# Pairwise interaction tower: tiles of four pairs by half features, second halves added by DMA, sums in 26 groups a chunk

## The edit

The number of steps stays 195 a chunk, and with it the multiplications on TensorE and on VectorE. For 180 of them the tile changes: it holds four pairs of one left field by 32 of the 64 features (rather than two pairs by 64), and two steps make a unit, the first half's features in `product`, the second's in `product_y`. An adding DMA issued by GpSimd adds `product_y` onto `product` (512 KB; 70 such units in the first chunk, 90 in each later one), and the sum matmuls run once for the unit: 105 units a chunk. The 20 units of the first chunk with `d < 5` are summed without the DMA, by twice the matmuls. ScalarE lays the half features out four times over (`q_half`), in eight copies of 32x512 for each of nine fours of fields a chunk. The sums come in 26 groups of four units (the last has five), six steps late. GpSimd's lookups, before a stream of their own, are now spread between the adding DMAs. Weights have three slots instead of four, `product` ten, `product_y` five; some buffers of the layers share space.

```diff
-GROUP, LAG = 4, 2
+GROUP, LAG = 4, 6
-G_SLOTS, W_SLOTS, T_SLOTS, R_SLOTS = 10, 4, 3, 8
+G_SLOTS, W_SLOTS, T_SLOTS, R_SLOTS, Y_SLOTS, QH_SLOTS = 10, 3, 3, 10, 5, 3
...
+for _d in range(QUADS):
+    FIRST.append(len(STEPS))
+    for _m in range(2 * _d):
+        UNITS.append((len(STEPS), len(STEPS) + 1))
+        STEPS += [("half", _d, _m, 0), ("half", _d, _m, 1)]
+    UNITS.append((len(STEPS),))
+    STEPS.append(("pair", _d, 2 * _d))
+    if _d % 2 == 1:
+        UNITS.append((len(STEPS),))
+        STEPS.append(("own", _d))
...
+def by_dma(c, u):
+
+    return len(UNITS[u]) == 2 and (c > 0 or STEPS[UNITS[u][0]][1] >= 5)
...
+    for c in range(CHUNKS):
+        for u in range(NU):
+            for _ in range(2 if by_dma(c, u) or c > 0 or u > 24 else 1):
+                if waiting and turned[waiting[0][0] * KP + waiting[0][1] - G_SLOTS] < c * NU + u:
+                    LOOKUPS.setdefault((c, u), []).append(waiting.pop(0))
...
         @block.gpsimd
...
+            def add_halves(c, u):
+                s = Y_SLOT[c, u]
+                pool.wait_ge(product_ready, c * NS + UNITS[u][1] + 1)
+                pool.dma_start(product[:, (c * NU + u) % R_SLOTS, :, :], product_y[:, s, :, :], accum_op=ALU.add)\
+                    .then_inc(halves_added[s], 16)
...
             for c in range(CHUNKS):
...
-                for k in range(KP):
-                    lookup(c, k)
+                for u in range(NU):
+                    if by_dma(c, u):
+                        add_halves(c, u)
+                    for row in LOOKUPS.get((c, u), []):
+                        lookup(*row)
 
         @block.scalar
...
+            def lay_halves(c, d):
...
+                for a in range(4):
+                    field = q[64 * (a % 2):64 * (a % 2) + 64, q_place(c, 2 * d + a // 2), :]
+                    for s in range(2):
+                        last = nc.scalar.copy(q_half[EH * a:EH * a + EH, i % QH_SLOTS, s, :],
+                                              field[EH * s:EH * s + EH, :])
+                last.then_inc(halves_ready, 1)
...
         @block.vector
...
+            def product_slot(c, n):
+                u = UNIT_OF[n]
+                i = c * NU + u
+                if n == UNITS[u][0]:
+                    if i >= R_SLOTS:
+                        pc, pu = divmod(i - R_SLOTS, NU)
+                        dve.wait_ge(summed, pc * NG + GROUP_OF[pu] + 1)
+                    return product[:, i % R_SLOTS, :, :]
+                s = Y_SLOT[c, u]
+                if Y_BEFORE[c, u]:
+                    pc, pu = Y_BEFORE[c, u]
+                    if by_dma(pc, pu):
+                        dve.wait_ge(halves_added[s], 16 * Y_READS[pc, pu])
+                    else:
+                        dve.wait_ge(summed, pc * NG + GROUP_OF[pu] + 1)
+                return product_y[:, s, :, :]
...
         @block.tensor
...
+            def sum_features(c, g):
...
+                for u in GROUPS[g]:
+                    summands += [(u, h, product[:, (c * NU + u) % R_SLOTS, h, :]) for h in range(2)]
+                for u in GROUPS[g]:
+                    if by_dma(c, u):
+                        pe.wait_ge(halves_added[Y_SLOT[c, u]], 16 * Y_READS[c, u])
+                    else:
+                        pe.wait_ge(product_ready, c * NS + UNITS[u][-1] + 1)
+                        if len(UNITS[u]) == 2:
+                            summands += [(u, h, product_y[:, Y_SLOT[c, u], h, :]) for h in range(2)]
...
+                    last = nc.tensor.matmul(z_ps[32 * grp:32 * grp + 32, :], weights, tile,
+                                            start=(nth == 0 and grp not in begun),
+                                            stop=((nth == BLOCK - 1 or g == NG - 1) and ends[grp] == i))
...
+                    for g in range(NG):
+                        due = UNITS[GROUPS[g][-1]][-1] + 1 + LAG
+                        if n == due:
+                            sum_features(c, g)
```

More of the change, by code:

```diff
@@ L12 @@
 KP = FIELDS // 2
[L16 to L23, removed]
-GROUP, LAG = 4, 2
-ZT = 64
-NZ = -(-2 * NS // ZT)
-LAST_Z = 2 * NS // ZT * ZT
+QUADS = FIELDS // 4
+EH = E // 2
+STEPS, UNITS, FIRST = [], [], []
+for _d in range(QUADS):
[8 more added lines that the diff above has]
+        STEPS.append(("own", _d))
+NS, NU = len(STEPS), len(UNITS)
+UNIT_OF = [u for u, steps in enumerate(UNITS) for _ in steps]
+OWN = [n for n, step in enumerate(STEPS) if step[0] == "own"]
+GROUP, LAG = 4, 6
+GROUPS = [range(u, u + GROUP) for u in range(0, NU - 1, GROUP)]
+GROUPS[-1] = range(GROUPS[-1].start, NU)
+NG = len(GROUPS)
+GROUP_OF = [g for g, units in enumerate(GROUPS) for _ in units]
+BLOCK = 4
+NZ = -(-NG // BLOCK)
 GRAN = 1024
 W_COL = [0]
-for _k, _m in STEPS:
-    W_COL.append(W_COL[-1] + (P if _m is not None else 2 * P))
+for _step in STEPS:
+    W_COL.append(W_COL[-1] + (2 * P if _step[0] == "own" else P))
 NW = W_COL[-1] // GRAN
-G_SLOTS, W_SLOTS, T_SLOTS, R_SLOTS = 10, 4, 3, 8
-TWICE = 12
+G_SLOTS, W_SLOTS, T_SLOTS, R_SLOTS, Y_SLOTS, QH_SLOTS = 10, 3, 3, 10, 5, 3
+TWICE = 8
 PIECES = H1 // P + H2 // P + 1
@@ L42, in pair_index, with pairs_of @@
     return i * FIELDS - i * (i + 1) // 2 + j - i - 1
[L45 to L57, removed]
+def pairs_of(u, h):
+    step = STEPS[UNITS[u][0]]
+    if step[0] == "half":
+        return [(2 * step[2] + h, 4 * step[1] + a) for a in range(4)]
+    if step[0] == "pair":
+        return [(2 * step[2] + h, 4 * step[1] + 2 + a) for a in range(2)]
+    a = 2 * step[1] - 2 + 2 * h
+    return [(2 * a + 2, 2 * a + 3), (2 * a, 2 * a + 1)]
@@ new lines, with _second_halves @@
+Z_PLACE, Z_ROWS = {}, {}
+for _u in range(NU):
+    for _h in range(2):
+        _blk = GROUP_OF[_u] // BLOCK
+        _nth = 2 * (_u - GROUPS[_blk * BLOCK].start) + _h
+        _at = (_blk, _nth % (3 if _blk == NZ - 1 else 4))
+        Z_PLACE[_u, _h] = _at + (Z_ROWS.get(_at, 0),)
+        Z_ROWS[_at] = Z_ROWS.get(_at, 0) + len(pairs_of(_u, _h))
+def by_dma(c, u):
+    return len(UNITS[u]) == 2 and (c > 0 or STEPS[UNITS[u][0]][1] >= 5)
+Y_SLOT, Y_BEFORE, Y_READS = {}, {}, {}
+def _second_halves():
+    users, reads = [], [0] * Y_SLOTS
+    for c in range(CHUNKS):
+        for u in range(NU):
+            if len(UNITS[u]) == 2:
+                s = len(users) % Y_SLOTS
+                Y_SLOT[c, u] = s
+                Y_BEFORE[c, u] = users[-Y_SLOTS] if len(users) >= Y_SLOTS else None
+                users.append((c, u))
+                if by_dma(c, u):
+                    reads[s] += 1
+                Y_READS[c, u] = reads[s]
@@ L60, in q_place @@
+_second_halves()
 def q_place(c, k):
     return c % 2 * TWICE + k if k < TWICE else TWICE + k
[L64 to L78, removed]
+TURNS, HALVES = {}, {}
@@ new lines, in _turns, with turn, halve @@
+def _turns():
+    def turn(c, n, k, of):
+        TURNS.setdefault((c, n), []).append((of, k))
+    def halve(c, n, d, of):
+        HALVES.setdefault((c, n), []).append((of, d))
+    for k in range(KP):
+        d = k // 2
+        if k < 2:
+            n = 0
+        elif k < 10:
+            n = max(FIRST[d] - 3, FIRST[d - 1])
+        else:
+            n = {5: 36, 6: 52, 7: 76, 8: 98, 9: 118}[d] + 8 * (k % 2)
+        turn(0, n, k, 0)
+        if k % 2 == 1 and d > 0:
+            halve(0, n, d, 0)
+    for c in range(1, CHUNKS):
+        for k in range(TWICE):
+            turn(c - 1, 136 + 7 * k if c == 1 else 108 + 10 * k, k, c)
+        for d in (1, 2):
+            halve(c - 1, 143 + 18 * d if c == 1 else 122 + 20 * d, d, c)
+        halve(c, 4, 3, c)
+        for k in range(TWICE, KP):
+            n = 12 + 8 * (k - TWICE)
+            turn(c, n, k, c)
+            if k % 2 == 1:
+                halve(c, n + 2, k // 2, c)
@@ new lines, with _lookups @@
+_turns()
+LOOKUPS = {}
+def _lookups():
+    turned = {}
+    for (c, n), those in TURNS.items():
+        for of, k in those:
+            turned[of * KP + k] = c * NU + UNIT_OF[n]
+    waiting = [(i // KP, i % KP, t, h) for i in range(G_SLOTS, CHUNKS * KP) for t in range(ROWT) for h in range(2)]
+    for c in range(CHUNKS):
+        for u in range(NU):
+            for _ in range(2 if by_dma(c, u) or c > 0 or u > 24 else 1):
+                if waiting and turned[waiting[0][0] * KP + waiting[0][1] - G_SLOTS] < c * NU + u:
+                    LOOKUPS.setdefault((c, u), []).append(waiting.pop(0))
+    assert not waiting
@@ L82 @@
+_lookups()
 SLOT_OF, PIECE_SLOT, FREED = {}, {}, []
+LAYERS = (10, 14, 18)
 def _slots():
@@ L93, in _slots @@
         for n in range(NS if c < CHUNKS else 1):
[L94 removed]
+            if c > 0 and (n == LAYERS[0] or c == CHUNKS):
                 take((c - 1, 0), PIECE_SLOT, ("layer", (c - 1) * PIECES + 2))
                 take((c - 1, 2), PIECE_SLOT, ("layer", (c - 1) * PIECES + 4))
[L97 removed]
+            if c > 0 and (n == LAYERS[1] or c == CHUNKS):
                 take((c - 1, 4), PIECE_SLOT, ("layer", (c - 1) * PIECES + 6))
[L99 removed]
+            if c > 0 and (n == LAYERS[2] or c == CHUNKS):
```

(191 more changed lines are left out.)

19 lines of the change are left out of this document (14 added, 5 removed).

## What the kernel has to compute

```python
e = jnp.stack([tbl_0[ids[:, 0]], ..., tbl_39[ids[:, 39]]], axis=1)      # 2048 x 40 x 64
p, q = e[:, rowidx], e[:, colidx]                                       # 780 pairs
z = jnp.einsum('bie,fie,bif->bi', p, param, q)                          # 2048 x 780
h = jnp.concatenate([z, dense_ctx], axis=1)
h = jnp.maximum(h @ W_top1 + b_top1, 0.0)                               # 796 x 512
h = jnp.maximum(h @ W_top2 + b_top2, 0.0)                               # 512 x 256
y = h @ W_top3                                                          # 256 x 1
```

## The kernel as it stood

| | before |
|---|---|
| time, median of 3 runs (lowest, highest) | 1333.7 us (1333.64, 1333.81) |
| profiled execution: own time, span in the trace | 1333.64 us, 1331.8 us |
| granted TensorE clock, mean | 0.997 |
| busy: PE (TensorE matmul) | 1284.0 us, 96% of the span |
| busy: DVE (VectorE) | 902.3 us, 68% |
| busy: POOL (GpSimd) | 604.7 us, 45% |
| busy: ACT (ScalarE) | 166.2 us, 12% |
| chain that ended last | PE 93%, POOL 4% |

### Its profile

How to read it: one execution, slowest core, us unless ns; L and a number is a source line. 1 busy time by engine, 2 the same in 40 slices (tenths; PEclk the granted TensorE clock), 3 DMA queues, 4 the chain that set the end, 5 groups by cost and what they waited for, 6 DMA issues and landing times.

```text
span 1331.8 us, 16649 instructions
## 1 busy us (share of the span) xinstructions
PE 1284.0 (96%) x6864; PEld 456.6 (34%) x6864; DVE 902.3 (68%) x783; ACT 166.2 (12%) x217; POOL 604.7 (45%) x646
## 2 busy tenths in 40 slices
PE   0699999999999999999999999999999999999999
PEld 0233333333333333333343333333334333333333
DVE  0377777777527788778715878877761777888870
ACT  0111102001111101000121110100121110100101
POOL 7777777777777771666622660466500000000000
PEclk9899999999999999999999999999999999999999
DMA  5122222222212221222201221222210111111100
GB/s 170 42 60 74 75 74 74 74 60 75 59 43 74 75 74 55 70 71 72 66 14 42 79 63 49 61 70 71 70 32 16 49 48 48 48 48 48 33 0 1
DMA packets 37795, 77.34 MB, mean 58 GB/s; under 512 B 14404, under 2 KB 14404, under 8 KB 37576
## 3 DMA queue, kind: packets, MB, share of 16 engines
q1 hardware_dynamic: 17232, 55.26, 13.0%
q0 software_dynamic: 20480, 21.01, 6.9%
q10 hardware_dynamic: 8, 0.01, 0.0%
HBM read 76.22 MB, written 0.01 MB: 57 GB/s over the span
## 4 chain that ended last, share of the span: by engine, by line
PE 93%; POOL 4%; issue 1%; DMA 0%; ACT 0%
PE t_ps L351 50%; PE z_ps L365 27%; PE t_ps L378 6%; POOL rows L211 4%; PE x_ps L331 3%; PE t_ps L390 2%; PE t_ps L345 1%; PE t_ps L346 1%; PE t_ps L381 1%; PE t_ps L352 1%; PE t_ps L398 1%; DMA rows<-tbl,ids_sb 0%; DMA ids_sb<-ids 0%; ACT z_last L249 0%; ACT y_sb L265 0%
## 5 line engine op out<-in xcount | busy, mean ns | idle before, releaser
L314 DVE TENSOR_TENSOR product<-t_ps,q 128x1024 f32<-128x1024 f32 x760 | 878.9, 1216 | 297.8 <-PE t_ps L352 297.8
L211 POOL DMA_INDIRECT rows<-tbl,ids_sb x640 | 604.1, 944 | 355.9 <-issue 185.6
L352 PE MATMUL t_ps<-q,w 64*128 64x512 f32 x1520 | 713.6, 608 | 0.0
L351 PE MATMUL t_ps<-q,w 64*128 64x512 f32 x1520 | 713.0, 607 | 0.0
L351 PEld LDWEIGHTS t_ps<-q,w 64*128 64x128 f32 x1520 | 262.7, 187 | 395.1 <-DVE product L314 199.9
L365 PE MATMUL z_ps<-product,ones 128*32 128x512 f32 x3120 | 378.3, 599 | 0.0
L352 PEld LDWEIGHTS t_ps<-q,w 64*128 64x128 f32 x1520 | 262.7, 187 | 0.0
L365 PEld LDWEIGHTS z_ps<-product,ones 128*32 128x32 f32 x3120 | 82.0, 109 | 267.7 <-DVE product L314 143.4
L231 ACT COPY q<-x_ps 128x512 f32<-128x512 f32 x80 | 46.8, 585 | 662.1 <-PE x_ps L331 662.1
L331 PE MATMUL x_ps<-ident,rows 128*128 128x128 f32 x320 | 54.6, 295 | 44.8 <-DMA rows<-tbl,ids_sb 44.8
L314 DVE TENSOR_TENSOR product<-t_ps,own_q 128x1024 f32<-128x1024 f32 x20 | 24.5, 1224 | 93.7 <-PE t_ps L346 93.3
(11 more groups left out here) (21 smaller groups left out, 89.6 us busy)
## 6 DMA issues: line engine op xcount, KB each, us to landing
w<-w_steps SPq DMA_DIRECT2D x100, 512.0 KB, 3.4
rows<-tbl,ids_sb POOLq DMA_INDIRECT x640, 2.4
w_sb<-w SPq DMA_DIRECT2D x1, 1792.0 KB, 10.7
w_sb<-w SPq DMA_DIRECT2D x1, 512.0 KB, 11.3
ids_sb<-ids SPq DMA_DIRECT2D x1, 240.0 KB, 8.9
z_last<-dense_t SPq DMA_DIRECT2D x1, 128.0 KB, 8.7
ids_sb<-ids SPq DMA_DIRECT2D x1, 80.0 KB, 2.1
y<-y_sb ACTq DMA_DIRECT2D x4, 2.0 KB
```

What stands on the lines that cost most here:

```text
L211: nc.gpsimd.indirect_dma_start(rows[:, s, t, h * E:(h + 1) * E], None, tables[2 * k + h], bass.IndirectOffsetOnAxis(idx, axis=0)).then_inc ...
L314: nc.vector.tensor_tensor(product[:, i % R_SLOTS, :, :], t_ps[:, SLOT_OF[c, n] % T_SLOTS, :, :], by, ALU.mult)\
L351: nc.tensor.matmul(out[:, 0, :], ws[0:64, 0:P], x[0:64], start=True, stop=True)
L352: last = nc.tensor.matmul(out[:, 1, :], ws[64:128, 0:P], x[64:128], start=True, stop=True)
```

## Forecast, written ahead of the run

TensorE was taken to bound the kernel: 1333.7 us less 160 us for removed sum matmuls gave a floor near 1174 us, and 40 us of waits made 1215 us; range 1165 to 1330 us in 8 of 10 cases.

## Measured

Change in run time: +17.5%.

| | before | after |
|---|---|---|
| time, median of 3 runs (lowest, highest) | 1333.7 us (1333.64, 1333.81) | 1567.36 us (1557.66, 1575.38) |
| profiled execution: own time, span | 1333.64, 1331.8 us | 1557.66, 1555.9 us |
| granted TensorE clock, mean | 0.997 | 0.925 |
| busy PE, POOL | 1284.0, 604.7 us | 1263.2, 965.5 us |

The kernel became slower: ratio 1.1748, 95% interval 1.1641 to 1.1854.

A forecast was written before the change was run, and what follows sets the result against it.

The forecast's parts named there:

- 40 us on all waits: Allowance added to the 1174 us floor for waits on VectorE, GpSimd and the DMA engines, giving 1215 us.
- The 680 that go save about 160 us, nearly all on the path: TensorE's sum matmuls: 880 instead of 1560, at 0.23 to 0.24 us each, leaving a floor near 1174 us.
- VectorE's 9.3 us for eight steps: VectorE needs about 1.16 us a step, so eight steps come close to TensorE's own time for them.
- GpSimd "about 1210 us in all": GpSimd's total: 640 lookups at 1.23 us with issue time, plus 340 adding DMAs if each costs as much.
- The DMA engines: the term: 340 adding DMAs at a weight load's 1.64 us are 560 us, which fits beside the two queues' 265 us.
- The forecast's own way to slower: Adding DMAs take 3.3 us, VectorE waits for second-half slots, kernel ends near 1385 us; chance of slower overall 0.20.
- ScalarE's copies fit into its idle time: On ScalarE, the change's copies were claimed short enough for its idle time; no size of their own was given.

## Looking back

### Why the prediction was wrong

Forecast: 1215 us, faster; measured: 1567.36 us against 1333.7 us before. The step that failed let the new work of GpSimd and of the DMA engines pass because its totals fit into the whole time, and put 40 us on all waits. The main cause of the outcome: the adding DMAs arrive too late for TensorE's sums, and TensorE waits 226.5 us for them. Two limits hold them, one behind the other: GpSimd's instruction stream, in which the adds stand behind lookups, in the first three chunks, and the DMA engines' time for the adds. With the adds cut from 512 to 32 KB and the lookups after the first chunk left out, the kernel took 1269.5 us; with only the adds cut 1480.0 us, with only the lookups out 1446.2 us. One alone gives back 87 or 121 us, both 298 us, since the other limit still holds when one is gone. These kernels leave out most of each add, or the later lookups: their times are prices of the two limits, not times to be had.

- "The 680 that go save about 160 us, nearly all on the path": of 1560 matmuls of sums 880 stay. The count was right, the path was not. Eight steps take 10.98 us before (sums start at 503.02 and 508.51 us, twice 5.49 us) and 9.97 us with adds of 32 KB, in the last chunk, where TensorE waits 1.4 us in all for adds. The saving is 1.0 us, not the 1.9 us of the eight matmuls removed, for VectorE, 1.13 us a product, is nearly as busy as TensorE: before, it waits for TensorE twice in eight steps (0.87 and 0.92 us), now once (0.82 us), and that one wait is what is saved. The forecast saw that VectorE's 9.3 us for eight steps "come close" to TensorE's own time, and left its sum without any waits at 1333.7 - 160 = 1174 us all the same. With small adds and no later lookups the kernel gains 28 us in a middle chunk, 23 us in the last, and loses 15 us in the first: 64 us in all instead of 160.
- GpSimd "about 1210 us in all" was a good sum: 636.2 us of lookups, 192.6 us of issue time and 334.0 us of adds, 1163 us measured. What failed is that it was compared with the whole time. The work isn't spread over it: 625 of the 640 lookups and 256 of the 340 adds are issued in the first three chunks, in program order, an add behind two lookups. One add and two lookups take 3.64 us of GpSimd, where VectorE and TensorE could give the product for an add every 2.5 us (four in 9.97 us). In the second chunk, with the adds at 32 KB, GpSimd is busy or issuing for 331 of 384 us, against the 290.6 us that the chunk takes with the later lookups out as well.
- The DMA engines: the term took an add at the 1.64 us of a plain load, 560 us in all. An add costs 2.78 us of all 16 engines, 946 us in all, twice the 1.37 us of a plain copy of the same bytes. By totals, 340 x 2.78 + 265 = 1210 us would still have fitted into 1334 us. By stretches it doesn't: 90 adds, 25 weight loads (1.6 us each) and the lookups ask the engines for 250 + 41 + 23 = 314 us in a chunk whose other work takes 291 us, and few adds run while TensorE is at the network's layers. With the later lookups left out, the middle chunks still take 336 us; in the second the DMA engines are at 0.97 from 550 to 750 us and at 0.23 in the 38 us behind, at the layers. The forecast's own way to slower, an add at 3.3 us for twice a plain transfer, had the ratio right, but a chance of 0.2, a sum of 1385 us by totals, and the wait at VectorE's slots for second halves: VectorE waited 1.1 us for them, TensorE 226.5 us at its sums.
- The waits were put at 40 us, all together. TensorE waited 226.5 us, and ran slower behind waits: one group of sums took 3.64 us at a granted clock of 0.50 after 5.27 us of idle time, and 1.92 us at 1.00 after 0.55 us. The clock's mean fell to 0.91 in the middle chunks, and the same matmuls kept PE busy for 1263.2 us instead of the 1183.5 us with small adds and no later lookups. 226.5 + 79.7 us, less the 18.5 us of waits for adds that stay there, are 288 us, the difference between the spans of the two profiled executions (1555.9 and 1267.6 us).
- That ScalarE's copies fit into its idle time held: 343.7 us busy, and VectorE waited for them 2.5 us once.

On the price of the add: 2.78 us against 1.37 us for a plain copy of the same bytes, which takes 196 us off the kernel. The page "Collectives: The Full Stack" of the Trainium skill (section "The bandwidth ceiling: the fold count and why AG ≠ RS ≠ AR") says of collectives that a reducing transfer runs at about half the rate of a copying one because of its second source read, and not because the adding takes time. The ratio of the traces here, 2.03, agrees with the half; the plain copy drops the second read and the adding together, so no run here tells which of them costs it. The page "DMA: Bandwidth & Descriptors" of the Trainium skill (section "SWDGE vs HWDGE vs iDMA") says that only GpSimd can issue an accumulating DMA; no run here shows it. By that, what could leave GpSimd's stream is not the adds.

Left open: whether another order of the same lookups and adds, adds for only part of the units, or a longer lag with more slots, so that adds also run beside the layers, would end below the kernel before; none was tried.

### What to carry to other kernels

Price work that moves to another engine by stretch and in program order, not by its total against the whole time: here both GpSimd and the DMA engines had room by total, and both were late where TensorE needed them. Before counting a removed matmul as time, redo the period of the loop with the next engine's rate: here 1.0 us of the 1.9 us came off, since VectorE was nearly as busy as TensorE. When two limits stand close together, take each away alone and both together; only the pair shows what the change would be worth without them (here 1269.5 us against 1446.2 and 1480.0 us).

### What the runs showed of the hardware

- An adding DMA within SBUF of 512 KB costs all 16 engines 2.78 us, a plain copy 1.37 us (in the mean, from the software queue's share of the span).
- Its instruction on GpSimd takes 998 ns in the mean with 512 KB and 1008 ns with 32 KB, 564 ns for a plain copy; with the later lookups out it took 864 ns. A lookup of 128 rows keeps GpSimd for 1.23 us (before) to 1.30 us (after) with its issue time.
- The same group of sum matmuls took 3.64 us after 5.27 us of idle time on TensorE, at a granted clock of 0.50, and 1.92 us after 0.55 us, at 1.00.
